# An MoE block behind a recurrent layer: each unit takes the packed chunk of gate and up first

## The diff under test

Each unit takes the packed chunk of gate and up first and then the two full ones (`ORDER`), and their down chunks follow in the same order. The weights are split in the order packed, narrow, gate, up, down. On ScalarE and VectorE the whole way of the packed h stands at the head of the unit, ahead of the first weight pieces and of the first block of the next unit's tokens; the unit ends with a full chunk. The waits on PSUM buffers, on weights and on h are moved to fit. Parts of the diff that only rename indices are left out.

```diff
--- before.py
+++ after.py
@@ -35,8 +35,11 @@
 W_WIDE = 2 * W_UP
 W_DOWN = W_WIDE + DC * P
 W_ALL = W_DOWN + FC * D
-GATE, UP, WIDE_GU, NARROW_GU, DOWN = range(5)
+WIDE_GU, NARROW_GU, GATE, UP, DOWN = range(5)
 SPLITS = 5
+
+
+ORDER = (FC - 1, 0, 1)
 GU = DC * F
 WW = 2 * GU + FC * D
 PIECES = ((0, GU), (GU, 2 * GU), (2 * GU, WW))
...
@@ -333,7 +337,7 @@
             def load_set(h, split, g_src, u_src, d_src):
                 for j, src in ((0, g_src), (1, u_src)):
                     if split is not None:
-                        sp.wait_ge(s_w, split + NARROW_GU + 1)
+                        sp.wait_ge(s_w, split + GATE + j + 1)
                     lo, hi = PIECES[j]
                     sp.dma_start(raw[:, h, lo:hi].rearrange("p (c f) -> p c f", c=DC), src
                                  ).then_inc(s_ld[j][h], 16)
@@ -576,8 +580,9 @@
                 half = raw_half(n)
                 if j == DOWN:
                     act.wait_ge(s_ld[2][half], 32 * raw_loads(n))
-                else:
-                    act.wait_ge(s_ld[min(j, UP)][half], 16 * raw_loads(n))
+                elif j == WIDE_GU:
+                    for i in range(2):
+                        act.wait_ge(s_ld[i][half], 16 * raw_loads(n))
                 if u >= SH:
                     act.wait_ge(s_dd if j == DOWN else s_ud, 3 * (u - 1))
                 copy(split_part(w_hi, u % 2, j), raw_part(half, j)).then_inc(s_wh, 1)
@@ -611,15 +616,14 @@
                     act.wait_ge(s_pre, 64)
                 act.wait_ge(s_gd, q + 1)
                 act.wait_ge(s_h, q)
-                n, k = tokens(q // 3), (P, P, WIDE)[q % 3]
+                n, k = tokens(q // 3), (WIDE, P, P)[q % 3]
                 a.activation(sg[0:k, 0:n], p_gu[2 * q % 3][0:k, 0:n], ACT.Silu).then_inc(s_sg, 1)
 
             def narrow_low(u):
                 n = tokens(u)
-                act.wait_ge(s_ud, 3 * u + FC)
-                act.wait_ge(s_ht, 3 * u + FC - 1)
-                copy(h_sb[WIDE:P, 0:n], p_gu[(2 * (3 * u + FC - 1) + 1) % 3][WIDE:P, 0:n]
-                     ).then_inc(s_nl, 1)
+                act.wait_ge(s_ud, 3 * u + 1)
+                act.wait_ge(s_ht, 3 * u)
+                copy(h_sb[WIDE:P, 0:n], p_gu[(2 * 3 * u + 1) % 3][WIDE:P, 0:n]).then_inc(s_nl, 1)
 
             def silu_narrow(u):
                 act.wait_ge(s_f, u + 1)
@@ -628,9 +632,9 @@
 
             def h_hi(q):
                 act.wait_ge(s_h, q + 1)
-                if q % 3 == 2:
+                if q % 3 == 0:
                     act.wait_ge(s_he, q // 3 + 1)
-                n, k = tokens(q // 3), KF[q % 3]
+                n, k = tokens(q // 3), KF[ORDER[q % 3]]
                 copy(hT_hi[0:k, q % 2, 0:n], h_sb[0:k, 0:n]).then_inc(s_hth, 1)
 
             def wT_hi(i, c):
@@ -692,11 +696,11 @@
             st_hi(2)
             q(3)
             act.wait_ge(s_in, DC * B)
+            w_hi_piece(0, WIDE_GU)
+            w_hi_piece(0, NARROW_GU)
+            xg_hi(0)
             w_hi_piece(0, GATE)
             w_hi_piece(0, UP)
-            xg_hi(0)
-            w_hi_piece(0, WIDE_GU)
-            w_hi_piece(0, NARROW_GU)
             w_hi_piece(0, DOWN)
             st_hi(3)
 
@@ -720,11 +724,14 @@
                 nxt = u + 1 if SH <= u + 1 < UNITS else None
                 split = 1 if u == 0 else nxt
                 silu(3 * u)
+                narrow_low(u)
+                silu_narrow(u)
                 if u == 0:
                     h_hi(0)
                     act.wait_ge(s_out, TILES)
                 if split is not None:
-                    w_hi_piece(split, GATE)
+                    w_hi_piece(split, WIDE_GU)
+                    w_hi_piece(split, NARROW_GU)
                 if nxt is not None:
                     xt_hi(nxt, 0)
                 if u > 0:
@@ -735,9 +742,8 @@
                 if nxt is not None:
                     xt_hi(nxt, 1)
                 if split is not None:
+                    w_hi_piece(split, GATE)
                     w_hi_piece(split, UP)
-                    w_hi_piece(split, WIDE_GU)
-                    w_hi_piece(split, NARROW_GU)
                 if u < SH - 2 and u % 2 == 0:
                     xg_hi(u // 2 + 1)
                 silu(3 * u + 1)
@@ -749,8 +755,6 @@
                 if nxt is not None and blocks(nxt) > 3:
                     xt_hi(nxt, 3)
                 silu(3 * u + 2)
-                narrow_low(u)
-                silu_narrow(u)
                 h_hi(3 * u + 2)
             y_out(UNITS - 1, 0)
             y_out(UNITS - 1, 2)
@@ -908,41 +912,42 @@
                                    stop=(kc == DC - 1))
                 return mm
 
-            def gate_up_last(u):
-
-                q, n = 3 * u + FC - 1, tokens(u)
+            def gate_up_packed(u):
+
+                q, n = 3 * u, tokens(u)
                 routed = u < 2 or u >= SH
                 x_hi, x_lo = x_of(u)
+                pe.wait_ge(s_xt, u // 2 + 1 if u < SH else B + blocks_before(u + 1))
                 if routed:
                     pe.wait_ge(s_w, SPLITS * weight_set(u) + WIDE_GU + 1)
-                pe.wait_ge(s_h, q - 1)
+                if u > 0:
+                    pe.wait_ge(s_h, q - 1)
                 for kc in range(DC):
                     mm = three(p_gu[2 * q % 3][:, 0:n], wide_pass(u % 2, kc),
                                [x_hi[:, kc, 0:n], x_lo[:, kc, 0:n]], kc == 0, kc == DC - 1)
                 mm.then_inc(s_gd, 1)
                 if routed:
                     pe.wait_ge(s_w, SPLITS * weight_set(u) + NARROW_GU + 1)
-                pe.wait_ge(s_sg, q)
+                if u > 0:
+                    pe.wait_ge(s_sg, q)
                 narrow(p_gu[(2 * q + 1) % 3], u % 2, (x_hi, x_lo), n).then_inc(s_ud, 1)
 
-            def gate_up(u, c):
-
-                if c == FC - 1:
-                    gate_up_last(u)
+            def gate_up(u, i):
+
+                if i == 0:
+                    gate_up_packed(u)
                     return
-                q, n = 3 * u + c, tokens(u)
-                if c == 0:
-                    pe.wait_ge(s_xt, u // 2 + 1 if u < SH else B + blocks_before(u + 1))
+                q, n, c = 3 * u + i, tokens(u), ORDER[i]
                 for j, pos, done in ((0, 2 * q, s_gd), (1, 2 * q + 1, s_ud)):
-                    if c == 0 and (u < 2 or u >= SH):
-                        pe.wait_ge(s_w, SPLITS * weight_set(u) + j + 1)
-                    if j == 0 and c == 0 and u > 0:
+                    if i == 1 and (u < 2 or u >= SH):
+                        pe.wait_ge(s_w, SPLITS * weight_set(u) + GATE + j + 1)
+                    if j == 0 and i == 1:
                         pe.wait_ge(s_h, q - 1)
-                    elif j == 0 and c == 1 and u > 0:
-                        pe.wait_ge(s_f, u)
-                    elif j == 1 and c == 0 and u > 0:
-                        pe.wait_ge(s_he, u)
-                    elif j == 1 and c == 1:
+                    elif j == 0:
+                        pe.wait_ge(s_f, u + 1)
+                    elif i == 1:
+                        pe.wait_ge(s_he, u + 1)
+                    else:
                         pe.wait_ge(s_sg, q)
                     for kc in range(DC):
                         mm = three(p_gu[pos % 3][:, 0:n], gate_up_pass(u % 2, j, c, kc),
@@ -953,13 +958,14 @@
                 par = u // 2 % 2 if u < SH else u % 2
                 return xT_hi[par], xT_lo[par]
 
-            def down(u, c):
-
-                q, k = 3 * u + c, KF[c]
-                first = c == 0 and (u >= SH or u % 2 == 0)
-                last = c == FC - 1 and (u >= SH or u % 2 == 1)
+            def down(u, i):
+
+                q, c = 3 * u + i, ORDER[i]
+                k = KF[c]
+                first = i == 0 and (u >= SH or u % 2 == 0)
+                last = i == FC - 1 and (u >= SH or u % 2 == 1)
                 pe.wait_ge(s_ht, q + 1)
-                if c == 0 and (u < 2 or u >= SH):
+                if i == 0 and (u < 2 or u >= SH):
                     pe.wait_ge(s_w, SPLITS * weight_set(u) + DOWN + 1)
                 lo = W_DOWN + c * D
                 for t in range(blocks(u)):
...
+
+            def packed_h(u):
+                wide_h(u)
+                narrow_sum(u)
+                narrow_h(u)
 
             def xg_lo(b):
                 dve.wait_ge(s_xth, b + 1)
@@ -1400,12 +1411,13 @@
             base(1)
             st_lo(2)
             scans(3, [ranks, load_order, expert_order, main_slots])
-            base(2, [lambda: w_lo_piece(0, GATE), lambda: w_lo_piece(0, UP), lambda: xg_lo(0)])
+            base(2, [lambda: w_lo_piece(0, WIDE_GU), lambda: w_lo_piece(0, NARROW_GU),
+                     lambda: xg_lo(0)])
             st_lo(3)
-            w_lo_piece(0, WIDE_GU)
-            w_lo_piece(0, NARROW_GU)
+            w_lo_piece(0, GATE)
+            w_lo_piece(0, UP)
             w_lo_piece(0, DOWN)
-            mult(0)
+            packed_h(0)
```

(29 more changed lines are left out.)

## What the kernel has to compute

```python
def _moe_block(x2d, wg_router, w_gate, w_up, w_down, ws_gate, ws_up, ws_down):
    scores = jax.nn.softmax(x2d @ wg_router.T, axis=-1)
    topk_w, topk_idx = jax.lax.top_k(scores, TOP_K)
    ...
    g = jnp.einsum('ecd,edf->ecf', xe, w_gate)
    u = jnp.einsum('ecd,edf->ecf', xe, w_up)
    ye = jnp.einsum('ecf,efd->ecd', jax.nn.silu(g) * u, w_down)
    y_tok = ye[flat_idx, safe_pos] * vmask
    y = jnp.sum(y_tok.reshape(T, TOP_K, D) * topk_w[..., None], axis=1)
    sh = jax.nn.silu(x2d @ ws_gate) * (x2d @ ws_up) @ ws_down
    return y + sh
...
x = x + _L0_attn_ref(xn, W_in, W_out, decay, bias) + _L0_ffn_ref(xn, ...)
```

## The kernel as it stood

| | |
|---|---|
| median of 3 runs | 1167.62 us (1163.22 to 1170.08) |
| profiled execution | 1166.06 us, span 1164.3 us |
| TensorE busy | 1042.2 us, 90% of the span |
| VectorE, ScalarE, GpSimd busy | 609.4, 468.7, 420.1 us |
| chain that ended last | TensorE 83%, issue 8%, VectorE 6% |
| mean granted TensorE clock | 0.941 of full speed |

### Its profile

The page is one execution under the profiler, slowest core; times in us unless marked ns, Lnnn a source line. Parts: engine busy times, 40 slices in busy tenths (PEclk is TensorE's granted clock), DMA queues, the critical chain, the costliest instruction groups (busy, mean ns, idle before and its releaser), DMA issues.

```text
span 1164.3 us, 14211 instructions
## 1 busy us (share of the span) xinstructions
PE 1042.2 (90%) x5091; PEld 918.8 (79%) x5092; DVE 609.4 (52%) x947; ACT 468.7 (40%) x746; POOL 420.1 (36%) x350
## 2 busy tenths in 40 slices
PE   5999988322699999999999999999999999999993
PEld 4997776211488878888888888888999999999993
DVE  4778887000233346545555465554656565665651
ACT  4533331000122234445544455444546455555541
POOL 3000017777200021534444345443554445353422
PEclk9899998655699999999999999999999999999997
DMA  7406250000312033765677557775576767576623
GB/s 270 146 28 228 72 197 27 1 1 1 102 52 73 29 107 134 225 166 138 157 183 194 157 139 160 188 194 139 145 215 173 210 175 212 174 205 181 155 29 54
DMA packets 66471, 158.12 MB, mean 136 GB/s; under 512 B 10644, under 2 KB 12692, under 8 KB 66400
## 3 DMA queue, kind: packets, MB, share of 16 engines
q1 hardware_dynamic: 37632, 97.66, 24.5%
q0 software_dynamic: 27376, 57.10, 23.3%
q10 hardware_dynamic: 1392, 2.43, 0.7%
HBM read 114.94 MB, written 42.22 MB: 135 GB/s over the span
## 4 chain that ended last, share of the span: by engine, by line
PE 83%; issue 8%; DVE 6%; DMA 1%; ACT 1%; POOL 0%; DVEq 0%; POOLq 0%; ACTq 0%
PE p_gu L827 14%; PE p_gu L829 14%; PE p_gu L828 14%; PE p_y L827 10%; PE p_y L829 10%; PE p_y L828 10%; PE p_tx L998 5%; PE p_gu L907 3%; PE p_gu L905 3%; DMA raw<-L_attn_W_in 1%; DVE w_lo L1086 1%; PE p_y L813 1%; DVE scan L1320 1%; DVE eq L1174 1%; PE p_y L823 0%
## 5 line engine op out<-in xcount | busy, mean ns | idle before, releaser
L511 POOL DMA_INDIRECT out<-rows,ids x112 | 193.9, 1731 | 324.0 <-ACT rows L571 288.9
L827 PE MATMUL p_gu<-xT_hi,w_hi 128*128 128x384 f32 (+2 forms) x800 | 292.7, 366 | 15.7 <-issue 15.7
L829 PE MATMUL p_gu<-xT_hi,w_lo 128*128 128x384 f32 (+2 forms) x800 | 288.8, 361 | 19.1 <-issue 19.1
L828 PE MATMUL p_gu<-xT_lo,w_hi 128*128 128x384 f32 (+2 forms) x800 | 288.5, 361 | 17.0 <-issue 17.0
L497 POOL DMA_INDIRECT xnT<-xn_rows,ids x112 | 116.6, 1041 | 217.9 <-DVE wts L1449 121.5
L827 PE MATMUL p_y<-w_hi,hT_hi 128*128 128x512 f32 (+1 forms) x432 | 177.7, 411 | 17.5 <-issue 11.8
L828 PE MATMUL p_y<-w_lo,hT_hi 128*128 128x512 f32 (+1 forms) x432 | 171.9, 398 | 8.0 <-issue 8.0
L829 PE MATMUL p_y<-w_hi,hT_lo 128*128 128x512 f32 (+1 forms) x432 | 172.1, 398 | 7.3 <-issue 7.2
L829 PEld LDWEIGHTS p_gu<-xT_hi,w_lo 128*128 128x128 f32 x800 | 151.3, 189 | 32.4 <-issue 21.5
L827 PEld LDWEIGHTS p_gu<-xT_hi,w_hi 128*128 128x128 f32 x800 | 152.1, 190 | 30.5 <-issue 18.4
L828 PEld LDWEIGHTS p_gu<-xT_lo,w_hi 128*128 128x128 f32 x800 | 151.5, 189 | 30.7 <-issue 18.7
(11 more groups left out here) (168 smaller groups left out, 1233.4 us busy)
## 6 DMA issues: line engine op xcount, KB each, us to landing
raw<-L_ffn_w_gate SPq DMA_DIRECT2D x32, 704.0 KB
raw<-L_ffn_w_up SPq DMA_DIRECT2D x32, 704.0 KB
raw<-L_ffn_w_down SPq DMA_DIRECT2D x32, 512.0 KB
out<-rows SPq DMA_DIRECT2D x28, 256.0 KB, 2.3
xring<-L_attn_x SPq DMA_DIRECT2D x24, 256.0 KB, 3.8
raw<-L_ffn_w_down SPq DMA_DIRECT2D x32, 192.0 KB
xn_rows<-rows SPq DMA_DIRECT2D x16, 256.0 KB, 4.0
xring<-out SPq DMA_DIRECT2D x16, 256.0 KB, 3.9
```

The lines of the kernel that those rows point to most:

```text
L511: pool.indirect_dma_start(out=out[:, :], in_=y_sb[t][0:n, :], in_offset=None, out_offset=bass.IndirectOffsetOnAxis(ap=ids[0:n, col:col + 1 ...
L827: t_.matmul(dst, stat[0], mov[0], start=first, stop=False)
L828: t_.matmul(dst, stat[0], mov[1], start=False, stop=False)
L829: return t_.matmul(dst, stat[1], mov[0], start=False, stop=last)
```

## A guess before measuring

It took TensorE, busy without a gap in the expert units, as the bound. Start 1167.6 us, plus 35 for stalls at the second transpose, minus 1.4 for the wait at the end, gave 1201 us, range 1186 to 1213.

## On the chip

New time over old: 1.0401, so slower.

| | before | after |
|---|---|---|
| median | 1165.86 us (1161.31 to 1170.69, 10 runs) | 1212.78 us (1210.70 to 1214.21, 10 runs) |
| profiled execution, span | 1166.06, 1164.3 us | 1214.06, 1212.2 us |

The ratio is 1.0401, 95% interval 1.0378 to 1.0424: the kernel became slower by 47 us.

The account below looks back on a forecast made before the run.

Parts of the forecast that it names:

- Bound and kind of change: Expert units: TensorE busy without a gap at full granted clock, matmuls unchanged, so gains or losses come only from waits.
- The mechanism: Unit's head: packed h's way and weight pieces precede the next unit's first block; TensorE's second transpose had 1.2 us spare.
- The length of the chain: Packed copy to xT_lo: 4.0 us less 0.1 overlaps; stalls 0.85 us in 18 units, 1.4 in 14, 35 us.
- The cover: TensorE's transposes and down chunk hide about 3.1 us of the chain, about 0.7 less in three-block units.
- The forecast time: Whole kernel: 1201 us, range 1186 to 1213; slower by over 0.5% given 0.93.
- The later transposes keep their cover: Transposes after the stalled one in each unit: still covered, so nothing is won back.
- The end: Last unit: a full chunk's short chain hides under the preceding down chunk, removing a 1.36 us wait.
- The rival of the prediction: First block ready in time because pieces overlap more; only the tail's gain left, 1166 us; within 0.5% given 0.04.

## Review

### Why the prediction was right in direction and cause, and short in one term

**What the loss is.** The kernel lost 47 us (1165.86 to 1212.78) because TensorE, before its second transpose, waits for the low part of the next unit's first transposed block, once in each of 31 of the 32 units that transpose tokens for the next: 40.8 us of waiting in the trace where there had been 0.7. ScalarE and VectorE make that block late, because their lists now have the long way of the packed h in front of it, and on ScalarE two weight pieces as well. With ScalarE and VectorE alone reordered so that they take that block inside the way of the packed h, and TensorE still taking the packed chunk first, the kernel took 1164.24 us against 1161.64 before, measured side by side (ratio 1.0020, 0.9999 to 1.0042), and the wait fell to 0.9 us. So the order of chunks on TensorE by itself is not the cause.

**Bound and kind of change: right.** The prediction said that TensorE, busy without a gap in the expert units, sets the time, that its matmuls stay the same, and that only waits can move it. After the change it is idle for 8.9 of the 200 us from 700 on, at the full granted clock.

**The mechanism: right.** It said that the long way of the packed h now stands ahead of the first block on ScalarE, with two weight pieces, and that 1.2 us of slack are not enough. With the two pieces put behind the block on ScalarE alone the kernel took 1186.94 us against 1161.64 before, and the first two transposes stood 0.93 and 0.96 us closer together: the pieces' own 0.97 us. "PSUM — Partial Sum Buffer" of the Trainium skill, section "Engine vs sequencer instructions", says that the queues of ScalarE and VectorE are strict FIFO. The traces agree: in a 448-token unit ScalarE makes the block's high part 0.43 us after it has started the narrow weight piece, and not ahead of it, though the transpose that it reads ended more than 2 us earlier (708.60 and 710.96 us).

**The length of the chain: the step that was short.** The prediction put the stall at 0.85 us in 18 units and 1.4 us in 14, 35 us in all. Measured are 1.30 and 1.78 us, by the time from unit to unit, which give 18 x 1.30 + 14 x 1.78 = 48 us. The pieces of the sum were right one by one, within 0.05 us (from the start of the copy to the end of the narrow silu 1.79 us, the wide weight piece 0.54, the narrow one 0.43, the block's high part 0.63 to the start of its low part, the low part 0.69), but four small things add up in the 448-token unit. The prediction took off 0.1 us of overlaps and came to 3.9, and the chain was 4.11 (708.17 to 712.28). From the end of the low part to the start of the transpose 0.14 us passed, which it had not counted. The cover was 3.03 us and not 3.1: 3.23 between the two transposes before, less the 0.20 by which the copy starts after the first of them. And from the second to the third transpose 5.44 us passed, not 5.35: the four matmuls of the second transpose took 0.72 us instead of 0.63. So 4.11 + 0.14 - 3.03 + 0.09 = 1.31 us. In the 384-token unit the chain is 3.93 us (1115.12 to 1119.05) and the cover 2.35, 0.18 and 0.68 shorter; the prediction had 0.15 and 0.7, so there too it is the level of the sum that was short.

**The forecast time: inside the range by luck.** 1212.78 us lies 0.2 us below the upper end of 1186 to 1213, and the rise was 47 us where the sum had 33. The sum also started from 1167.6 us, and the median of all runs of the kernel before was 1165.86: that hid 1.7 us of the error.

**The later transposes keep their cover: right.** After the change the fourth block's transpose starts 3.29 us after the third's (717.86 to 721.15), as before (605.30 to 608.59); one unit alone had a new wait there, 0.71 us. Nothing is won back in the unit: 1.22 and 1.73 us between the transposes come out as 1.30 and 1.78 in the unit.

**The end: right, and small.** It said that the last unit's wait for the packed h, 1.36 us, would go. It went. From the start of the last unit's first transpose to the end the kernel took 0.7 us more, and if 1.8 of that are this unit's stall, the end gave 1.1 us back. In the kernel with the block inside the way of the packed h, which has no such stall, the same stretch was 0.7 us shorter than before (53.27 and 53.96 us).

**The rival of the prediction: fell.** It would have had the pieces overlap enough for the block to be in time, 1166 us. ScalarE's instructions came one behind the other, 0.54 and 0.43 us for the two weight pieces and 0.63 from the block's high part to the start of its low part, and the second transpose came 1.22 us late.

### What to carry to other kernels

Where one engine is saturated, go through the lists of the helper engines for what it waits on next, and count from the last event that the list needs to the operand's arrival, against the work that the saturated engine has in between. A long chain of hand-overs between two engines belongs where nothing urgent stands behind it; if it must come early, put the urgent operand into its pauses, as the kernel with the block inside the chain did (1164.24 us against 1161.64). A wait of a microsecond costs once in every unit, and 32 of them made 4%. In such a sum take measured start-to-start times, no rounded overlaps, and add the hop from the last producer to its consumer, here 0.14 us.

### What the runs showed of the hardware

A short gap can cost more than itself. A kernel with the old order of chunks, where ScalarE alone took the first block behind the high part of h and two evacuations of y, took 1246.83 us against 1161.64, 85 us more. TensorE stood idle for 1.4 or 2.1 us per unit there; in some units the granted clock went to 0.50 right after (1.2 GHz instead of 2.4, from 605.0 to a little past 608.0 us), in others it stayed at 1.00. The windows around the 2.08 us gap at 934 us, of the kind that left it alone (us, PE busy, clock, DMA share, GB/s):

```profile
933.50:934.00 0.50, 0.00 (x0) 1.00 0.00 0
...
935.00:935.50 0.50, 0.50 (x4) 1.00 0.87 102
```

Each fall cost the unit 1.6 us (27.3 against 25.7 us, 23.4 against 21.8 us), and 14 of them made 22 us of the profiled execution's 79. What tells the units apart is not shown. The length of a gap does not decide it either: with the two weight pieces behind the block one gap of 2.77 us was followed by a clock of 0.50 (429.5 to 432.5 us), and in the changed kernel one gap of 2.78 us was not (1.00 from 425 to 440 us). After the change itself, with gaps of 1.07 and 1.58 us, the clock stayed at 1.00 through 500 to 1100 us, so the loss in that stage is not the clock's. "TensorE: Matmul & The Clock Gate" of the Trainium skill, section "What's actually happening", says that the array's clock gate knows two levels, half and full, set by how busy the engine has been. The trace agrees: the windows inside the fall at 605 us read 0.50 and those outside 1.00, and each fall comes after idle time of TensorE, though not every idle time is followed by one.
